# An attention block in float32 on one core: projections, values and scores cut into strips of the TensorE array

## Chip, cores and metric

One core of one Trainium2 chip runs the whole kernel. The metric is device time of one execution in microseconds (us), the median of several runs. One further execution was profiled; its trace is read here.

## What is computed

The input `x` is 4 images of 256 channels and 32 x 32 pixels, all float32. The reference, cut to what matters:

```python
xn = _gn(x)                                   # group norm, 32 groups
qkv = einsum('oc,bcn->bon', w_qkv, xn[:, :128].reshape(B, 128, N))      # N = 1024
q, k, v = heads of 32 channels, 4 heads
attn = softmax(einsum('bhdn,bhdm->bhnm', q, k) * 32 ** -0.5, axis=-1)
out = einsum('bhnm,bhdm->bhdn', attn, v).reshape(B, 128, N)
out = einsum('oc,bcn->bon', w_proj, out)
out = batch_norm(out) * gamma + beta
return x + concatenate([out, xn[:, 128:]], axis=1)
```

## The kernel before

The four images run one after another. An image has 1024 queries in two halves of 512 (`n`) and 1024 keys in eight blocks of 128 (`m`), so 16 steps (`g`), and 64 in all (`s`). All matmuls are float32; in the trace each stands as two records of weight load and two of the matmul, called its two passes below.

In step `s` the engines do this:

- TensorE, `scores(s)` (L495): four matmuls, one per head. A head has 32 channels, so its keys and queries lie on 32 rows, and the four matmuls stand on four different sets of 32 rows of the array, with 128 columns (keys) each. They write to four PSUM banks. PSUM has three pairs of banks for scores; a step uses two, so `scores(s)` first waits until the first half of the exponentials of s-1 has been read out (`exp_done`).
- ScalarE, `exponentials(s)` (L382): two activations, two heads each, when all of `scores(s)` is done, into a ring of 8 steps in SBUF.
- VectorE, `add` (L792): adds the probabilities of the blocks of a half image to `acc`, 7 adds for 8 steps. A ring place is free again when it has been added and weighed.
- TensorE, `weigh(s)` (L510): four matmuls, one per head, of 128 rows (keys) and 32 columns (channels of the head), each to another 32 partitions of one bank.

The order of TensorE's program is written out by hand: in the pass of the loop for `s` stand `scores(s+1)`, `weigh(s-1)` and at most one further group:

- `make_qk` (L474): queries or keys of the next image, 128 rows by 128 columns, 512 columns moving; four per image.
- `make_v` (L481): values of the next image, four blocks of 128 keys, each a matmul with the normalised input as weights and 128 columns moving; two groups per image.
- `project` (L490): the output projection of a half image.
- `sum_up` (L526): sums of `acc` over the keys, four matmuls against ones, 128 rows by 32 columns each.
- averages over channel groups for the group norm (L471), in four steps.

At the start the first queries, keys and values are made before and between the first scores. At the end the last sums (`last_part`, L538) are made in halves of 256 columns, and their reciprocals, a last projection in two pieces (L642), a range check on GpSimd and the batch norm follow. Behind a branch that is not taken with these inputs stands a version of the attention that subtracts maxima.

```python
wait(pe, exp_done, s * 2 - 1)
for h in range(HEADS):
    rows = slice(h * D, (h + 1) * D)
    made = nc.tensor.matmul(ps_s[:, (2 * s + h // 2) % PAIRS, h % 2], ...
made.then_inc(scores_done, 1)
```

Of the kernel before, what the change touches and what calls it, by code (L numbers as in the profile page):

```python
# [11 lines left out]
P = 128  # L12
HEADS = 4
# [3 lines left out]
BANK = 512  # L17
# [10 lines left out]
PAIRS = 3  # L28
# [4 lines left out]
def conv_attention(nc: bass.Bass, x, w_qkv, w_proj, gamma, beta, out):  # L33
# [3 lines left out]
    D = P // HEADS  # L37
# [11 lines left out]
    with ExitStack() as ctx:  # L49
        def sb(name, shape, dt=F32):  # L50
            return ctx.enter_context(nc.sbuf_tensor(name, shape, dt))

        def psum(name, shape):
            return ctx.enter_context(nc.psum_tensor(name, shape, F32))

        def sem(name):
            return ctx.enter_context(nc.semaphore(name))
# [3 lines left out]
        w_T = sb("w_T", [P, 4, P])  # L61
# [15 lines left out]
        xn = sb("xn", [P, N])  # L77
        qk = sb("qk", [P, 2, 2, N])
# [13 lines left out]
        o_n = sb("o_n", [P, BANK])  # L92
        o_last = sb("o_last", [P, BANK])
# [10 lines left out]
        ps_s = psum("ps_s", [P, PAIRS, 2, BANK])  # L104
# [23 lines left out]
        qk_done = sem("qk_done")  # L128
# [22 lines left out]
        proj_done = sem("proj_done")  # L151
# [35 lines left out]
        def wait(eng, semaphore, value):  # L187

            if value > 0:
                eng.wait_ge(semaphore, value)  # L190
# [9 lines left out]
        def qk_steps(b):  # L200

            return QK_FIRST if b == 0 else QK_LATER

        def v_steps(b):

            return V_FIRST if b == 0 else V_LATER
# [13 lines left out]
        def qk_taken(eng, b, i):  # L220


            if b == 0:
                wait(eng, qk_by_dve, (1, 1, 1, 2)[i])
                wait(eng, qk_by_act, (0, 1, 2, 2)[i])
            else:
                wait(eng, qk_by_act, 2 + (b - 1) * 4 + (i + 1))
# [224 lines left out]
        def _(pe):  # L452
# [13 lines left out]
            def group_means(i, j):  # L466
# [4 lines left out]
                nc.tensor.matmul(ps_x[:, 16 * j:16 * j + width], group_avg[:],  # L471
                                 (mv[:, cols, 0], spread[:, cols])[j], start=True, stop=True).then_inc(group_done, 1)

            def make_qk(b, i, dst):  # L474

                j, n = PIECE[i]
                wait(pe, xn_ready, n + 1 if b == 0 else b + 2)
                nc.tensor.matmul(dst, w_T[:, j, :], xn[:, n * BANK:(n + 1) * BANK], start=True,  # L478
                                 stop=True).then_inc(qk_done, 1)

            def make_v(b, n, dst):  # L481

                wait(pe, xn_ready, b + 2)
                for i in range(MC // NH):
                    m = n * MC // NH + i
                    made = nc.tensor.matmul(dst[:, i * P:(i + 1) * P], xn[:, m * P:(m + 1) * P], w_T[:, 2, :],  # L486
                                            start=True, stop=True)
                made.then_inc(v_done, 1)

            def project(f, dst):  # L490

                wait(pe, o_ready, f + 1)
                nc.tensor.matmul(dst, w_T[:, 3, :], o_n[:], start=True, stop=True).then_inc(proj_done, 1)  # L493

            def scores(s):  # L495


                b, g = divmod(s, STEPS)
                n, m = divmod(g, MC)
                if g in (0, MC // NH, MC):  # L500
                    qk_taken(pe, b, (0, MC // NH, MC).index(g) + 1)

                wait(pe, exp_done, s * 2 - 1)
                for h in range(HEADS):
                    rows = slice(h * D, (h + 1) * D)
                    made = nc.tensor.matmul(ps_s[:, (2 * s + h // 2) % PAIRS, h % 2], qk[rows, b % 2, 1, m * P:(m + 1) * P],  # L506
                                            qk[rows, b % 2, 0, n * BANK:(n + 1) * BANK], start=True, stop=True)
                made.then_inc(scores_done, 1)

            def weigh(s):  # L510
# [23 lines left out]
            def last_part(src, cols, dst, start, stop):  # L534


                for h in range(HEADS):
                    made = nc.tensor.matmul(dst[h * D:(h + 1) * D], ones[:], src[:, h, cols], start=start, stop=stop)  # L538
                return made

            for j in range(2):
                group_means(0, j)
                keep_busy(WARM_MEANS[j])
            pe.wait_ge(w_ready, 1)
            make_qk(0, 0, ps_s[:, 0, 0])
            make_qk(0, 1, ps_s[:, 1, 0])
            make_qk(0, 2, ps_o[:])

            scores(0)
            make_qk(0, 3, ps_s[:, 2, 0])  # L550
            make_v(0, 0, ps_s[:, 2, 1])

            pe.wait_ge(var_ready, 1)
            make_v(0, 1, ps_x[:])

            for s in range(B * STEPS):
                b, g = divmod(s, STEPS)
                f = b * NH  # L560
                more = b < B - 1
                if s < B * STEPS - 1:
                    if s == 0:

                        qk_taken(pe, 0, 3)
                        v_taken(pe, 0, 0)
                    scores(s + 1)
# [12 lines left out]
                if b and g == 0:  # L580
                    if b == 2:
                        wait(pe, var_ready, 3)
                    else:
                        v_taken(pe, b, 1)
                    project(f - 2, ps_x[:])
# [3 lines left out]
                if b and g == MC:  # L589
                    if more:  # L590
                        qk_taken(pe, b + 1, 3)
                    else:
                        wait(pe, sums_taken, f)
                    project(f - 1, ps_x[:])
# [6 lines left out]
                if more and g in qk_steps(b):  # L601
                    i = qk_steps(b).index(g)
# [10 lines left out]
                if more and g in v_steps(b):  # L613
                    n = v_steps(b).index(g)
                    if n:
                        v_taken(pe, b + 1, 0)
                    elif b:
                        wait(pe, sums_taken, f + 1)
                    else:
                        qk_taken(pe, 1, 3)  # L620
                    make_v(b + 1, n, ps_x)
# [4 lines left out]
            for s in steps:  # L626
                wait(pe, exp_done, s * 2 + 2)
                for i in range(PIECES):
                    made = last_part(probs[:, s % RING], LAST_COLS[i], LAST_SUMS[i], s == steps[0], s == steps[-1])
# [7 lines left out]
            weigh(B * STEPS - 1)  # L637

            project(last_f - 1, ps_s[:, 2, 1])
            for i, cols in enumerate(LAST_COLS):  # L640
                wait(pe, o_ready, last_f + i + 1)
                nc.tensor.matmul(ps_s[:, 0, 0, cols], w_T[:, 3, :], o_last[:, cols], start=True,  # L642
                                 stop=True).then_inc(proj_done, 1)

            pe.wait_ge(range_known, 1)
            nc.tensor.matmul(ps_s[0:1, 1, 0, 0:B * NH * SC], ones[:, 0:1], in_range[:, 2], start=True,
                             stop=True).then_inc(count_done, 1)

            with pe.If(needs_maxima(pe)):
                with pe.Fori(0, B) as b:  # L650
                    pe.wait_ge(full_xn, b + 1)
                    for j in range(2):
# [3 lines left out]
                        for n in range(NH):  # L656
                            cols = slice(n * BANK, (n + 1) * BANK)
                            made = nc.tensor.matmul(ps_qkv[:, cols], w_T[:, j, :], xn[:, cols], start=True, stop=True)
# [3 lines left out]
                    for m in range(MC):  # L662
                        cols = slice(m * P, (m + 1) * P)
                        made = nc.tensor.matmul(ps_qkv[:, cols], xn[:, cols], w_T[:, 2, :], start=True, stop=True)
                    made.then_inc(full_qkv, 1)
                    with pe.Fori(0, MC) as c:
                        i = b * MC + c
                        pe.wait_ge(full_qkv_taken, b * 3 + 3)
                        pe.wait_ge(full_q, i + 1)
                        for h in range(HEADS):  # L670
                            rows = slice(h * D, (h + 1) * D)
                            for n in range(NH):
                                cols = slice(n * BANK, (n + 1) * BANK)
                                made = nc.tensor.matmul(ps_rows[:, cols], q_chunk[rows, :], k_full[rows, cols],
                                                        start=True, stop=True)
                            made.then_inc(full_scores, 1)
                            pe.wait_ge(full_probs, i * HEADS + (h + 1))
                            for m in range(MC):
                                cols = slice(m * P, (m + 1) * P)
                                made = nc.tensor.transpose(ps_turned[:, cols], e_full[:, cols], ident[:])  # L680
                            made.then_inc(full_turned, 1)
                            pe.wait_ge(full_turned_taken, i * HEADS + (h + 1))
                            for m in range(MC):
                                made = nc.tensor.matmul(ps_o[rows, 0:P], v_T[:, 0, m, rows],
                                                        e_turned[:, m * P:(m + 1) * P], start=(m == 0),
                                                        stop=(m == MC - 1))
# [273 lines left out]
```

## Time and profile before

| what | value |
|---|---|
| median of 3 runs | 208.76 us (208.28 to 208.77) |
| the profiled execution, its own time | 209.08 us |
| its span in the trace | 207.3 us |
| TensorE matmuls busy | 184.9 us, 89% of the span, 1296 records |
| VectorE busy | 167.2 us, 81% |
| ScalarE busy | 155.6 us, 75% |

The span is the time from the first to the last instruction of the trace; the execution's own time has 1.8 us around it. Busy shares of TensorE say little alone, as its matmuls overlap and the ends of their records are modelled; starts are what to compare. The chain of waits follows the work back from the last instruction, at each step to what released it.

### The profile page before, as it was taken

The numbers are of one execution on the slowest core, as the hardware profiler recorded it, in microseconds if no ns is written. First come the engines' busy times: TensorE is split into PE (matmuls) and PEld (weight loads), VectorE is DVE, ScalarE is ACT, GpSimd is POOL, SyncE is SP. The second block draws the span as 40 slices with busy tenths as digits, with TensorE's granted clock in tenths as the row PEclk, the third lists the DMA queues.
The fourth block names the chain that finished last, engine by engine and source line by source line (L and its number), as shares of the span: only waits on it lengthen the run. The fifth ranks groups of instructions, "written<-read, shape, count | busy, mean of one in ns | idle before, by whom it ended". The sixth has DMA issues, their size and how long they took to land.

```text
span 207.3 us, 3271 instructions
## 1 busy us (share of the span) xinstructions
PE 184.9 (89%) x1296; PEld 57.3 (28%) x1296; DVE 167.2 (81%) x169; ACT 155.6 (75%) x185; POOL 8.9 (4%) x19
## 2 busy tenths in 40 slices
PE   4797999999999999999999999999999989999600
PEld 4644312223312222233222222233122122124200
DVE  1387899677999997588898978589987997895875
ACT  2125888788879778887888888878888888884383
POOL 3100050000000000000010000000000000000400
PEclk9999999999999999999999999999999999999955
DMA  5880000000100000000100010000300022005027
GB/s 181 312 367 0 3 0 0 3 0 3 52 5 0 2 21 35 0 2 5 51 0 3 1 52 0 3 2 7 145 6 2 2 73 83 2 25 208 26 104 304
DMA packets 6859, 10.82 MB, mean 52 GB/s; under 512 B 2748, under 2 KB 3260, under 8 KB 6844
## 3 DMA queue, kind: packets, MB, share of 16 engines
q1 hardware_dynamic: 6012, 10.35, 13.4%
q10 hardware_dynamic: 832, 0.26, 0.5%
q8 instruction: 11, 0.18, 0.3%
q14 instruction: 4, 0.03, 0.0%
HBM read 6.29 MB, written 4.25 MB: 51 GB/s over the span
## 4 chain that ended last, share of the span: by engine, by line
PE 72%; ACT 14%; DVE 4%; DMA 4%; issue 2%; POOL 1%; ACTq 1%; POOLq 0%
PE ps_s L506 35%; PE ps_o L522 17%; ACT probs L382 13%; PE ps_x L478 6%; PE ps_x L486 4%; PE ps_x L493 3%; DMA w_rows<-in_L_conv_w_proj 3%; PE ps_x L531 3%; DVE y_sb L937 3%; PE ps_s L478 1%; DMA sums_c<-sums 1%; PE ps_x L471 1%; DVE rec_last L873 1%; PE ps_x L538 1%; PE ps_s L486 0%
## 5 line engine op out<-in xcount | busy, mean ns | idle before, releaser
L382 ACT ACTIVATE probs<-ps_s 128x1024 f32<-128x1024 f32 x128 | 124.1, 1021 | 28.1 <-PE ps_s L506 28.1
L792 DVE TENSOR_TENSOR acc<-acc,probs 128x2048 f32<-128x2048 f32 x46 | 105.1, 2285 | 11.5 <-ACT probs L382 11.1
L506 PE MATMUL ps_s<-qk 32*128 32x512 f32 x512 | 73.0, 639 | 5.7 <-ACT probs L382 3.9
L522 PE MATMUL ps_o<-probs,v_T 128*32 128x512 f32 x512 | 67.9, 604 | 0.0
L506 PEld LDWEIGHTS ps_s<-qk 32*128 32x128 f32 x512 | 20.2, 182 | 51.2 <-ACT probs L382 27.9
L792 DVE TENSOR_TENSOR acc<-probs 128x2048 f32<-128x2048 f32 x8 | 18.3, 2291 | 10.6 <-ACT probs L382 10.6
L522 PEld LDWEIGHTS ps_o<-probs,v_T 128*32 128x32 f32 x512 | 10.3, 108 | 47.8 <-issue 23.3
L709 DVE BATCH_NORM_STATS2 stats<-x_sb 128x6 f32<-128x512 f32 x16 | 10.2, 681 | 4.6 <-DMA x_sb<-in_x 4.6
L478 PE MATMUL ps_x<-xn,w_T 128*128 128x512 f32 x24 | 13.5, 644 | 0.0
L303 POOL TENSOR_TENSOR r<-g_var,half 128x1 f32<-128x1 f32 (+2 forms) x3 | 5.0, 1655 | 101.8 <-DVE g_var L741 101.8
L457 PE MATMUL ps_s<-ident,group_avg 128*128 128x128 f32 x36 | 6.5, 349 | 2.6 <-POOL group_avg L296 2.6
L486 PEld LDWEIGHTS ps_x<-w_T,xn 128*128 128x128 f32 x56 | 6.8, 191 | 5.0 <-issue 5.0
L486 PE MATMUL ps_x<-w_T,xn 128*128 128x128 f32 x56 | 8.0, 286 | 0.0
L341 ACT COPY qk<-ps_x 128x512 f32<-128x512 f32 x12 | 7.1, 588 | 0.9
L531 PE MATMUL ps_x<-acc,ones 128*32 128x512 f32 x56 | 7.3, 592 | 0.0
L493 PE MATMUL ps_x<-o_n,w_T 128*128 128x512 f32 x12 | 6.8, 644 | 0.0
L457 PEld LDWEIGHTS ps_s<-ident,group_avg 128*128 128x128 f32 x36 | 5.9, 253 | 2.6 <-POOL group_avg L296 2.6
L937 DVE TENSOR_TENSOR y_sb<-y_sb,x_sb 128x512 f32<-128x512 f32 x8 | 5.5, 692 | 1.2 <-ACT y_sb L448 1.2
L448 ACT ACTIVATE y_sb<-y_sb,bn 128x512 f32<-128x512 f32 x8 | 5.8, 800 | 1.0 <-DVE bn L904 1.0
L478 PEld LDWEIGHTS ps_x<-xn,w_T 128*128 128x128 f32 x24 | 3.6, 188 | 10.1 <-issue 10.1
L806 DVE TENSOR_TENSOR o_n<-o_raw,rec 128x512 f32<-128x512 f32 x7 | 4.8, 685 | 1.7 <-DMA rec<-rec_d 1.7
L811 DVE BATCH_NORM_STATS2 y_stats<-y_sb 128x6 f32<-128x512 f32 x7 | 4.8, 686 | 0.0
(90 smaller groups left out, 74.9 us busy)
## 6 DMA issues: line engine op xcount, KB each, us to landing
x_sb<-in_x SPq DMA_DIRECT2D x7, 512.0 KB, 8.8
out<-x_sb SPq DMA_DIRECT2D x4, 512.0 KB, 3.0
out<-y_sb SPq DMA_DIRECT2D x8, 256.0 KB, 2.0
rec<-rec_d SPq DMA_DIRECT2D x7, 256.0 KB
x_sb<-in_x SPq DMA_DIRECT2D x2, 256.0 KB, 3.6
w_rows<-in_L_conv_w_qkv ACTq DMA_DIRECT2D x1, 192.0 KB, 3.8
sums_c<-sums SPq DMA_DIRECT2D x8, 8.0 KB
rec_d<-rec_c SPq DMA_DIRECT2D x7, 8.0 KB, 1.4
```

What stands on the lines that cost most here:

```text
L341: nc.scalar.copy(qk[:, b % 2, j, n * BANK:(n + 1) * BANK], src).then_inc(qk_by_act, 1)
L382: nc.scalar.activation(probs[:, s % RING, 2 * p:2 * p + 2], ps_s[:, (2 * s + p) % PAIRS], ACT.Exp, scale=SCALE).then_inc(exp_done, 1)
L457: nc.tensor.matmul(ps_s[:, 0, 0, 0:P], group_avg[:], ident[:], start=True, stop=True)
L478: nc.tensor.matmul(dst, w_T[:, j, :], xn[:, n * BANK:(n + 1) * BANK], start=True, stop=True).then_inc(qk_done, 1)
L486: made = nc.tensor.matmul(dst[:, i * P:(i + 1) * P], xn[:, m * P:(m + 1) * P], w_T[:, 2, :], start=True, stop=True)
L493: nc.tensor.matmul(dst, w_T[:, 3, :], o_n[:], start=True, stop=True).then_inc(proj_done, 1)
L506: made = nc.tensor.matmul(ps_s[:, (2 * s + h // 2) % PAIRS, h % 2], qk[rows, b % 2, 1, m * P:(m + 1) * P], qk[rows, b % 2, 0, n * BANK:(n ...
L522: made = nc.tensor.matmul(ps_o[rows], v_T[:, b % 2, m, rows], probs[:, s % RING, h], start=(m == 0), stop=(m == MC - 1))
L531: made = nc.tensor.matmul(ps_x[h * D:(h + 1) * D], ones[:], acc[:, n, h], start=True, stop=True)
L709: made = nc.vector.bn_stats(stats[:, i, n, :], x_sb[:, t, b, n * BANK:(n + 1) * BANK])
L792: nc.vector.tensor_tensor(acc[:, n], old, probs[:, s % RING], ALU.add).then_inc(add_done, 1)
L937: nc.vector.tensor_tensor(y_sb[:, f, :], y_sb[:, f, :], x_sb[:, 0, b, n * BANK:(n + 1) * BANK], ALU.add)\
```

## The change

Four functions of TensorE's program are written otherwise; what they compute is the same.

- `make_qk`, `project` and the last pieces: one matmul with 128 columns of weights becomes four with 32 columns each, to 32 partitions each. All four read the same moving columns.
- `make_v`: each block of 128 keys becomes four strips of 32 keys.
- `scores`: each head's 128 keys become two strips of 64, so eight matmuls of 32 rows by 64 columns instead of four of 32 by 128; first the lower 64 keys of all heads, then the upper 64. The two strips of a head read the same queries.

The semaphore still goes up once per group, at its last matmul. No other engine's program changes.

```diff
+            STRIPS = [slice(c * D, (c + 1) * D) for c in range(P // D)]
             def make_qk(b, i, dst):
-                nc.tensor.matmul(dst, w_T[:, j, :], xn[:, n * BANK:(n + 1) * BANK], start=True,
-                                 stop=True).then_inc(qk_done, 1)
+                for strip in STRIPS:
+                    made = nc.tensor.matmul(dst[strip], w_T[:, j, strip], xn[:, n * BANK:(n + 1) * BANK], start=True,
+                                            stop=True)
+                made.then_inc(qk_done, 1)
             def make_v(b, n, dst):
                 for i in range(MC // NH):
                     m = n * MC // NH + i
-                    made = nc.tensor.matmul(dst[:, i * P:(i + 1) * P], xn[:, m * P:(m + 1) * P], w_T[:, 2, :],
-                                            start=True, stop=True)
+                    for c, strip in enumerate(STRIPS):
+                        keys = slice(m * P + c * D, m * P + (c + 1) * D)
+                        made = nc.tensor.matmul(dst[strip, i * P:(i + 1) * P], xn[:, keys], w_T[:, 2, :],
+                                                start=True, stop=True)
             def project(f, dst):
-                nc.tensor.matmul(dst, w_T[:, 3, :], o_n[:], start=True, stop=True).then_inc(proj_done, 1)
+                for strip in STRIPS:
+                    made = nc.tensor.matmul(dst[strip], w_T[:, 3, strip], o_n[:], start=True, stop=True)
+                made.then_inc(proj_done, 1)
             def scores(s):
-                for h in range(HEADS):
-                    rows = slice(h * D, (h + 1) * D)
-                    made = nc.tensor.matmul(ps_s[:, (2 * s + h // 2) % PAIRS, h % 2], qk[rows, b % 2, 1, m * P:(m + 1) * P],
-                                            qk[rows, b % 2, 0, n * BANK:(n + 1) * BANK], start=True, stop=True)
+                for c in range(2):
+                    wide = slice(c * P // 2, (c + 1) * P // 2)
+                    keys = slice(m * P + wide.start, m * P + wide.stop)
+                    for h in range(HEADS):
+                        rows = slice(h * D, (h + 1) * D)
+                        made = nc.tensor.matmul(ps_s[wide, (2 * s + h // 2) % PAIRS, h % 2], qk[rows, b % 2, 1, keys],
+                                                qk[rows, b % 2, 0, n * BANK:(n + 1) * BANK], start=True, stop=True)
...
-                nc.tensor.matmul(ps_s[:, 0, 0, cols], w_T[:, 3, :], o_last[:, cols], start=True,
-                                 stop=True).then_inc(proj_done, 1)
+                for strip in STRIPS:
+                    made = nc.tensor.matmul(ps_s[strip, 0, 0, cols], w_T[:, 3, strip], o_last[:, cols], start=True,
+                                            stop=True)
+                made.then_inc(proj_done, 1)
```

On TensorE, in image 0 from the step with the sums to the second group of values, the program before has these rows (line, operation, output and inputs, size of the output, how many; `ps_x` is the bank that projections, sums and values share):

```order
35 L522 MATMUL ps_o<-probs,v_T 32x512 x4
36 L531 MATMUL ps_x<-acc,ones 32x512 x4
37 L506 MATMUL ps_s<-qk 128x512 x4
38 L522 MATMUL ps_o<-probs,v_T 32x512 x4
39 L478 MATMUL ps_x<-xn,w_T 128x512
40 L506 MATMUL ps_s<-qk 128x512 x4
41 L522 MATMUL ps_o<-probs,v_T 32x512 x4
42 L486 MATMUL ps_x<-w_T,xn 128x128 x4
```

With the change the same place reads:

```order
35 L535 MATMUL ps_o<-probs,v_T 32x512 x4
36 L544 MATMUL ps_x<-acc,ones 32x512 x4
37 L519 MATMUL ps_s<-qk 64x512 x8
38 L535 MATMUL ps_o<-probs,v_T 32x512 x4
39 L482 MATMUL ps_x<-xn,w_T 32x512 x4
40 L519 MATMUL ps_s<-qk 64x512 x8
41 L535 MATMUL ps_o<-probs,v_T 32x512 x4
42 L493 MATMUL ps_x<-w_T,xn 32x128 x16
```

Nothing has changed its place; the groups are cut finer, and projections and values now have the size of the weighing and of the sums.

## Rows read from the trace of the kernel before

**Rows 1.** Page, the chain that ended last, by engine and by line.

```profile
PE 72%; ACT 14%; DVE 4%; DMA 4%; issue 2%; POOL 1%; ACTq 1%; POOLq 0%
PE ps_s L506 35%; PE ps_o L522 17%; ACT probs L382 13%; PE ps_x L478 6%; PE ps_x L486 4%; PE ps_x L493 3%; DMA w_rows<-in_L_conv_w_proj 3%; PE ps_x L531 3%; DVE y_sb L937 3%; PE ps_s L478 1%; DMA sums_c<-sums 1%; PE ps_x L471 1%; DVE rec_last L873 1%; PE ps_x L538 1%; PE ps_s L486 0%
```

**Rows 2.** Chain in order of time, quiet steps: start us, length us, what.

```profile
159.24 1.18 PE ps_s L506 x8
...
160.44 1.03 ACT probs L382
...
161.52 1.19 PE ps_s L506 x8
```

**Rows 3.** Busy us by engine in a full and a quiet stretch; granted clock third from last.

```profile
64.20:79.60 15.40, 15.40 (x97) 3.79 (x96) 14.28 (x15) 12.90 (x17) 0.00 (x0) 1.00 0.06 19
...
159.20:166.10 6.90, 6.42 (x50) 1.45 (x50) 6.23 (x7) 5.78 (x7) 0.00 (x0) 1.00 0.03 2
```

**Rows 4.** Chain in order of time, full steps.

```profile
86.40 1.06 PE ps_x L493 x2
87.45 1.07 PE ps_s L506 x8
88.52 1.00 PE ps_o L522 x8
89.52 0.86 PE ps_x L531 x8
...
92.44 1.09 PE ps_x L486 x8
```

**Rows 5.** Groups of instructions: shapes, count | busy us, mean ns | idle before.

```profile
L792 DVE TENSOR_TENSOR acc<-acc,probs 128x2048 f32<-128x2048 f32 x46 | 105.1, 2285 | 11.5 <-ACT probs L382 11.1
...
L478 PE MATMUL ps_x<-xn,w_T 128*128 128x512 f32 x24 | 13.5, 644 | 0.0
...
L486 PE MATMUL ps_x<-w_T,xn 128*128 128x128 f32 x56 | 8.0, 286 | 0.0
L341 ACT COPY qk<-ps_x 128x512 f32<-128x512 f32 x12 | 7.1, 588 | 0.9
...
L493 PE MATMUL ps_x<-o_n,w_T 128*128 128x512 f32 x12 | 6.8, 644 | 0.0
```

**Rows 6.** Records of L506, L522, L531: count, duration ns min/median/max, starts us.

```profile
L506 PE MATMUL ps_s<-qk x512: 587/625/692, 14.4 to 186.5; 32*128 32x512 f32 x171
...
L522 PE MATMUL ps_o<-probs,v_T x512: 592/593/617, 21.9 to 191.8; 128*32 128x512 f32 x171
...
L531 PE MATMUL ps_x<-acc,ones x56: 592/592/592, 43.7 to 176.3; 128*32 128x512 f32 x56
```

**Rows 7.** Timeline of TensorE, narrow windows: start us, length us, engine, line.

```profile
88.91 0.61 PE L522 MATMUL ps_o<-probs,v_T 128*32 128x512 f32 x4
89.34 0.61 PE L531 MATMUL ps_x<-acc,ones 128*32 128x512 f32 x4
...
89.77 0.61 PE L531 MATMUL ps_x<-acc,ones 128*32 128x512 f32 x4
90.31 0.69 PE L506 MATMUL ps_s<-qk 32*128 32x512 f32 x1
```

**Rows 8.** Chain in order of time, the last sums in halves of 256 columns.

```profile
188.07 0.43 PE ps_x L538 x8
```

**Rows 9.** Timeline, windows of 10 and of 30 ns, the last sums.

```profile
187.89 0.38 PE L538 MATMUL ps_x<-probs,ones 128*32 128x256 f32 x1
...
187.89 0.40 PE L538 MATMUL ps_x<-probs,ones 128*32 128x256 f32 x4
```

**Rows 10.** Timeline, last add of image 0 and first load of its sums.

```profile
61.84 2.29 DVE L792 TENSOR_TENSOR acc<-acc,probs 128x2048 f32<-128x2048 f32 x1
...
65.72 0.13 PEld L531 LDWEIGHTS ps_x<-acc,ones 128*32 128x32 f32 x4 [0.30 <-issue]
```

## The prediction

> **What bounds the kernel now.** The chain of waits by engine and line comes first [rows 1]: 72% of the chain is TensorE and 14% ScalarE; the largest links are the scores (L506), the weighing (L522) and the exponentials (L382). The chain in order of time then shows two kinds of step, where a step is one block of 128 keys by 512 queries for four heads.
>
> In a quiet step the chain alternates between scores and the first exponential [rows 2]: scores start at 159.24, the exponential at 160.44, the next scores at 161.52. That is a loop of 2.28 us. Neither engine is full there: TensorE is busy for 6.42 of 6.90 us and ScalarE for 5.78 [rows 3]. `scores(s)` waits for the first half of the exponentials of s-1, and that half waits for all of `scores(s-1)`, so what counts is how long scores take from first weight load to signal.
>
> In a full step the chain never leaves TensorE [rows 4]: scores 1.07, weighing 1.00, and a third group, which is a projection (1.06), the sums of a half image (0.86) or four values blocks (1.09). That makes 3.13, 2.93 and 3.16 us. In a stretch of full steps TensorE is busy for 15.40 of 15.40 us at a granted clock of 1.00 [rows 3].
>
> The counts come from the groups and from the lines' own records [rows 5, 6]. Every program matmul stands as two records, two passes of half the work. So 512 score records are 64 steps; 24 L478 and 12 L493 records are 12 + 6 steps with a projection; 56 L531 records are 7 with sums; 56 L486 records are 7 groups of values, of which one runs at the start, so 6 steps. The remaining 31 of the 62 steps inside the loop are quiet.
>
> **Where the time of a group goes.** The sums are the key row. They make 512 columns in two passes in four strips of 32 columns, the shape of the weighing ahead of them, and cost 0.86 against 1.06 for a projection of the same columns on the whole array [rows 4]. The passes tell why [rows 7]. From the last pass of the weighing to the first of the sums it is 88.91 to 89.34, 0.43, the bare length of a pass. From the last pass of the sums to the first record of the scores, another shape, it is 89.77 to 90.31, 0.54: a change of shape costs 0.11. Also, the first pass behind a change carries its own weight load: a score record takes 692 ns at most and 587 at least, so a load of 128 columns shows 105 ns; a weighing record 617 against 592, so 32 columns show 25; a sums record is always 592, so no load shows [rows 6]. 0.11 and 0.105 together are the 0.2 between 1.06 and 0.86.
>
> **The change, part by part.**
>
> *Projections, 18 steps.* In four strips of 32 they have the shape of the weighing and take the place that sums have now: 1.06 becomes 0.86, 0.20 x 18 = **3.6 us**. These steps stay TensorE's: 3.13 becomes 2.93 at first, what a step with sums takes and bears now.
>
> *Values, 6 steps.* Each of four blocks of 128 keys becomes four strips of 32 keys, so 16 program matmuls of 128 columns instead of 4. The nearest row is the last sums, four strips of 256 columns in two passes in 0.43 us [rows 8]; a pass of 128 columns is half of 0.215, and eight of them make 0.86. 1.09 - 0.86 = 0.23, times 6 = **1.4 us**. The bounds are this 0.86 and what the same rows allow if their 54 ns per record (0.43 over 8) is a limit of handing over and not of the array: 32 records would take 1.72. I take 0.86, because three further records there start within 0.02 us of the first (0.40 against 0.38), 7 ns apart [rows 9].
>
> *Scores, 63 steps on the path.* Four tiles of 32 rows by 128 columns become eight of 32 rows by 64. No row shows that shape. The shape still changes twice per step, so both changes stay. The load that shows shrinks: on the line between 25 ns (32 columns) and 105 (128 columns) 64 columns lie at 52, a gain of 53. Against that, the last tile starts four records later, 4 x 7 = 27 ns. Net 0.027 x 63 = **1.7 us**, in quiet steps (through the loop) and full ones alike. The bounds: 53 with no price for the late start (3.3 us gained), and 27 lost if the two strips of one row group load their weights one after the other (104 ns again, 1.7 us lost). I take the middle: weighing loads four strips over the same rows, and shows only 25 ns.
>
> *Start.* The first three projections already run in one shape; one load of 0.1 goes there, and one more of 0.1 in front of the fourth projection: **0.2 us**.
>
> *Last pieces (L642) and the last projection.* Nothing: the chain at the end goes from the last sums through a reciprocal and a DMA of the sums to GpSimd, and these projections lie beside it.
>
> *What covers the rest.* VectorE's adds take 2.285 us [rows 5], as long as a quiet step of 2.28; at 2.25 they fall behind by 0.03 per step. A half image has 7 adds for 8 steps and the ring holds 8 steps, so this is borne. The tightest place is the end of image 0: the last add ends at 61.84 + 2.29 = 64.13 and the sums that need it load at 65.72 [rows 10], 1.6 us of room, of which shorter steps take under 1. If it went, sums would be late next.
>
> Sum: 3.6 + 1.4 + 1.7 + 0.2 = 6.9 us. The profiled execution took 209.08 us (span 207.3 and 1.8 around it), which gives 202.2; it lies 0.32 above the median 208.76, so the forecast against the median is **201.9 us**.
>
> **Rivals.**
>
> 1. *The two strips of a row group do not run side by side.* Both read the same queries from the same 32 rows, and nothing in the trace has two matmuls on one set of rows and one moving operand at the same time: the weighing's four strips each have another head's probabilities. If the second four tiles waited for the first, scores would cost two further passes, 2 x 0.43 = 0.85 per step, 63 x 0.85 = 53.6 us more, and the kernel 208.8 + 53.6 - 5.2 = **257 us**, slower. It decides early: the other terms give 5.2 us, so from 0.083 us per step above today's scores the kernel is slower. Against it: the weighing runs four streams through the same rows at 0.43 per pass. Chance 0.08.
>
> 2. *Weights of the second strip load behind the first.* The lower bound of the scores: 3.4 us less gain, **205.3 us**. Chance 0.10.
>
> 3. *Handing over limits the values.* 32 records at 54 ns: 1.72 us, 0.63 above today and 0.86 above my figure; times 6, 5.2 us less gain, **207.1 us**. Scores are not touched, as 16 x 54 = 0.86 is the length of their two passes. Chance 0.07. The Trainium skill (TensorE: Matmul & The Clock Gate, Part 1) has a rule for such a limit: with hardware decode off the sequencer spends about 62 ns per MATMUL, which binds where the array's work per matmul is shorter. By it 32 records take 1.98 us (an estimate from that page), and the sum would come to 208.6. The trace speaks against it as a steady rate, with 54 ns per record [rows 8].
>
> 4. *Nothing measurable.* Gains and losses of 2 and 3 together, or the chain of copies and exponentials closing in behind the shorter full steps. Full steps ask ScalarE for two exponentials of 1.03 and a copy or two of 0.6 [rows 2, 5], 2.6 to 3.2 us against 2.90; over several steps it stays under. About **208.5 us**, chance 0.03.
>
> **How the numbers follow.** The forecast has 0.72. With no price for the late start it would be 201.9 - 1.7 = 200.2; I set the low end at 200.0. The high end takes in rival 2 and its neighbourhood, 206.0; above it lie rivals 1, 3 and 4 with 0.18. A measurement of this kernel tells about 0.3% (0.6 us) from no change: faster by more 0.89 (forecast, rivals 2 and 3), within it 0.03, slower 0.08.
>
> **What the profile after would show.** Right: in full steps projections and values at 0.86 in the chain of waits, scores near 1.04, weighing 1.00; quiet loops of 2.25; projection records of 592 ns without a long first one; the first score record near 640 ns. Rival 1: scores near 1.9, or passes over 0.43. Rival 2: scores near 1.10. Rival 3: values over 1. If VectorE's adds stand behind the sums, the cover was misjudged.

## The result and the profile after

The changed kernel takes 202.78 us in the median (202.10 to 204.44, 4 runs) against 208.76 of before (208.28 to 209.67, 4 runs). The ratio is 0.972, with a 95% interval of 0.965 to 0.979. The forecast was 201.9 with a range of 200.0 to 206.0. The profiled execution took 202.88 us, with a span of 201.1, against 209.08 and 207.3.

The chain of waits in order of time, full steps of the changed kernel (start us, length us, what; the scores are L519 now, the weighing L535, the sums L544, the projection L501 and the values L493):

```profile
83.13 0.86 PE ps_x L501 x8
83.99 1.04 PE ps_s L519 x16
85.03 1.00 PE ps_o L535 x8
86.03 0.86 PE ps_x L544 x8
...
88.93 0.87 PE ps_x L493 x32
```

Against [rows 4] the projection went from 1.06 to 0.86, the values from 1.09 to 0.87 and the scores from 1.07 to 1.04; weighing and sums kept their 1.00 and 0.86. A full step takes 2.90 to 2.91 us, whichever group is in it.

The same view in quiet steps, to be held against [rows 2]:

```profile
155.50 1.20 PE ps_s L519 x16
...
156.72 1.03 ACT probs L382
...
157.79 1.20 PE ps_s L519 x16
```

Here nothing was gained: the loop was 2.28 us and is 2.29 to 2.30. Although the weights are loaded sooner, the exponential starts 1.22 us after the scores, where it was 1.20 before. From record starts in ns, median over the steps from the sixth on: 1209 before, 1223 after, and the loop without further waits 2286 and 2298.

The records of the scores and of two strip groups, as in [rows 6] (durations ns min/median/max):

```profile
L519 PE MATMUL ps_s<-qk x1024: 587/598/639, 13.7 to 180.3; 32*64 32x512 f32 x171
...
L482 PE MATMUL ps_x<-xn,w_T x96: 592/592/593, 33.6 to 118.9; 128*32 128x512 f32 x96
...
L493 PE MATMUL ps_x<-w_T,xn x224: 272/273/273, 16.5 to 135.5; 128*32 128x128 f32 x112
```

The longest score record is 639, so a load of 64 columns shows 639 - 587 = 52 ns, the value taken from the line between 25 and 105. No record of the projections or values inside the loop is longer than the shortest by more than 1 ns, so their loads don't show.

Busy time by engine in a stretch of full steps after (granted clock third from last):

```profile
64.81:73.51 8.70, 8.70 (x105) 1.96 (x107) 8.63 (x7) 7.26 (x10) 0.00 (x0) 1.00 0.03 4
```

TensorE still sets the pace, but VectorE is now busy for 8.63 of 8.70 us; in [rows 3] it was 14.28 of 15.40.

**How much of the difference is the change's.** The two profiled executions differ by 6.2 us. Some of it lies ahead of the first changed instruction. The chain at the start, of before:

```profile
1.28 6.16 DMA w_rows<-in_L_conv_w_proj
...
7.48 0.66 PE ps_o L463 x4
...
11.67 0.67 PE ps_s L478
```

and after:

```profile
2.65 3.78 PE ps_s L457 x16
6.43 0.85 PE ps_o L463 x4
...
11.01 1.02 PE ps_s L482 x5
```

In the execution before, the weights arrived at 7.43 and TensorE waited for them; after, they were there in time. The first projection starts 0.66 us sooner, and the program ahead of it is the same. So some 5.5 us is the change's. The loads of the scores, first to last, bound the stretch in between:

```profile
L506 PEld LDWEIGHTS ps_s<-qk x512: 181/182/184, 14.4 to 186.1; 32*128 32x128 f32 x171
```

```profile
L519 PEld LDWEIGHTS ps_s<-qk x1024: 127/130/132, 13.7 to 179.9; 32*64 32x64 f32 x171
```

From the start of the first load to that of the last it is 171.65 us before and 166.14 after, 5.5 less. This stretch is free of the start's luck, and the experiments below are compared by it too. The end, from the last of these loads to the end of the span, is 21.2 before and 21.3 after: the last pieces changed nothing, as forecast.

### The profile page after: what moved, and what is told of

It reads as the page before. It is cut to its first block, busy times and chain, and to the rows that moved or that the text cites. A ratio compares the mean times of both kernels' runs of the same rounds, so it can differ in the third digit from the quotient of the medians.

```text
span 201.1 us, 4979 instructions
## 1 busy us (share of the span) xinstructions
PE 178.7 (89%) x2150; PEld 51.5 (26%) x2150; DVE 167.0 (83%) x169; ACT 153.6 (76%) x185; POOL 8.9 (4%) x19
## 4 chain that ended last, share of the span: by engine, by line
PE 74%; ACT 15%; DVE 4%; issue 2%; POOL 2%; DMA 1%; ACTq 0%; POOLq 0%
PE ps_s L519 35%; PE ps_o L535 18%; ACT probs L382 14%; PE ps_x L482 5%; PE ps_x L493 3%; PE ps_x L544 3%; DVE y_sb L952 3%; PE ps_x L501 3%; PE ps_s L457 2%; PE ps_s L482 1%; DMA sums_c<-sums 1%; DVE rec_last L888 1%; PE ps_x L471 1%; PE ps_x L551 1%; PE ps_s L493 0%
## 5 line engine op out<-in xcount | busy, mean ns | idle before, releaser
L519 PE MATMUL ps_s<-qk 32*64 32x512 f32 x1024 | 71.4, 612 | 6.7 <-ACT probs L382 6.6
L535 PE MATMUL ps_o<-probs,v_T 128*32 128x512 f32 x512 | 68.0, 604 | 0.0
L519 PEld LDWEIGHTS ps_s<-qk 32*64 32x64 f32 x1024 | 15.3, 129 | 54.3 <-ACT probs L382 41.2
L535 PEld LDWEIGHTS ps_o<-probs,v_T 128*32 128x32 f32 x512 | 10.3, 108 | 51.1 <-ACT probs L382 40.6
L482 PE MATMUL ps_x<-xn,w_T 128*32 128x512 f32 x96 | 12.5, 592 | 0.0
L457 PE MATMUL ps_s<-ident,group_avg 128*128 128x128 f32 x36 | 7.0, 366 | 2.7 <-POOL group_avg L296 2.7
L493 PE MATMUL ps_x<-w_T,xn 128*32 128x128 f32 x224 | 7.4, 273 | 0.0
L493 PEld LDWEIGHTS ps_x<-w_T,xn 128*32 128x32 f32 x224 | 6.4, 110 | 3.6 <-issue 3.6
L544 PE MATMUL ps_x<-acc,ones 128*32 128x512 f32 x56 | 7.3, 592 | 0.0
L501 PE MATMUL ps_x<-o_n,w_T 128*32 128x512 f32 x48 | 6.2, 592 | 0.0
L482 PEld LDWEIGHTS ps_x<-xn,w_T 128*32 128x32 f32 x96 | 3.1, 110 | 7.2 <-issue 7.2
```

The costliest lines, as they stand in the source:

```text
L457: nc.tensor.matmul(ps_s[:, 0, 0, 0:P], group_avg[:], ident[:], start=True, stop=True)
L482: made = nc.tensor.matmul(dst[strip], w_T[:, j, strip], xn[:, n * BANK:(n + 1) * BANK], start=True, stop=True)
L493: made = nc.tensor.matmul(dst[strip, i * P:(i + 1) * P], xn[:, keys], w_T[:, 2, :], start=True, stop=True)
L501: made = nc.tensor.matmul(dst[strip], w_T[:, 3, strip], o_n[:], start=True, stop=True)
L519: made = nc.tensor.matmul(ps_s[wide, (2 * s + h // 2) % PAIRS, h % 2], qk[rows, b % 2, 1, keys], qk[rows, b % 2, 0, n * BANK:(n + 1) * BAN ...
L535: made = nc.tensor.matmul(ps_o[rows], v_T[:, b % 2, m, rows], probs[:, s % RING, h], start=(m == 0), stop=(m == MC - 1))
```

## Experiments

The forecast of 6.9 is 1.4 above 5.5, and the quiet loops say where. Below, the signal (the semaphore's step at the end of a group) is read by the start of the first exponential, counted in ns from the first weight load of the scores and taken as a median over the steps from the sixth on. Two things had to be told apart. Does the scores' part give its 1.7 us or only some 0.6? And why does the signal come later though the load is shorter? Theory A: the eight tiles free TensorE 27 ns sooner but signal 14 ns later. Within it, A1: every tile of a group puts the signal off, by some 15 ns; A2: two strips on the same rows hold each other up; A3: the 64-column shape itself is late.

**Scores whole again, the rest of the change kept** (e1_scores_whole), against the changed kernel:

```diff
-                for c in range(2):
-                    wide = slice(c * P // 2, (c + 1) * P // 2)
...
+                for h in range(HEADS):
...
+                    made = nc.tensor.matmul(ps_s[:, (2 * s + h // 2) % PAIRS, h % 2], qk[rows, b % 2, 1, m * P:(m + 1) * P],
...
```

> The change without its part on the scores: projections and values in strips, scores again as four tiles of 128 columns. Theory A (the strips of the scores free TensorE 27 ns sooner but signal 14 ns later): against the changed kernel full steps get 27 ns longer and quiet loops go from 2.298 back to 2.285; 35 x 0.027 - 27 x 0.0125 = 0.6 us slower than the change, some 203.7 us, 5.0 below the kernel before. Rival, the strips of the scores give what was forecast (1.7 us): 204.8.

Measured: 203.18 us against 208.34 of before on the same chip, ratio 0.974 (0.971 to 0.978). The stretch from first to last load of the scores is 166.7 us, 0.6 above the change. The chain shows both halves of it, a full step and a quiet loop:

```profile
64.03 1.07 PE ps_s L515 x8
65.10 1.00 PE ps_o L531 x8
66.09 0.86 PE ps_x L482 x8
...
155.13 1.19 PE ps_s L515 x8
...
156.33 1.03 ACT probs L382
...
157.41 1.19 PE ps_s L515 x8
```

The scores take 1.07 again, while the quiet loop is back at 2.28. Projections and values in strips alone bring 171.65 - 166.73 = 4.9 us. Theory A holds; the 1.7 us do not.

**Scores in strips alone** (e2_scores_alone), against the kernel before:

```diff
-                for h in range(HEADS):
...
-                    made = nc.tensor.matmul(ps_s[:, (2 * s + h // 2) % PAIRS, h % 2], qk[rows, b % 2, 1, m * P:(m + 1) * P],
...
+                for c in range(2):
...
+                    wide = slice(c * P // 2, (c + 1) * P // 2)
...
```

> The scores in strips alone, projections and values whole as before. Theory A: full steps 3.096 and 2.898 (27 ns less), quiet loops 2.298 (12 ns more), in sum 0.6 us below the kernel before, 208.2. Rival (the forecast's term): 1.7 us below, 207.1.

Measured: 207.72 us against 208.34, ratio 0.9970 (0.9941 to 0.9999), 0.6 us. The stretch is 171.0, 0.6 below before. In the chain the scores of full steps are 1.04 and the projection between them is still whole, and the quiet loop is 2.30:

```profile
66.62 1.00 PE ps_o L526 x8
67.61 1.05 PE ps_x L478 x2
68.67 1.04 PE ps_s L510 x16
...
159.48 1.20 PE ps_s L510 x16
...
160.70 1.03 ACT probs L382
...
161.78 1.20 PE ps_s L510 x16
```

By the times the gain lies between 0.0 and 1.2 us: hardly clear of no change, and below the 1.7 that was forecast. That it is 0.6 the trace tells more closely than the times.

**Only the lower 64 keys** (x1_four_lower) **and only heads 0 and 1** (x2_two_heads), four tiles of 64 columns each from the fourth step on:

```diff
-                for c in range(2):
...
+                if s < 3:
+                    tiles = [(h, c) for c in range(2) for h in range(HEADS)]
+                else:
+                    tiles = [(h, 0) for h in range(HEADS)]
...
```

In the second the last of these lines reads:

```diff
+                    tiles = [(h, c) for h in range(2) for c in range(2)]
```

> From the fourth step on only the lower 64 keys of each block get new scores (four tiles of 32 rows by 64 columns, one per head); the upper 64 keep what an earlier step left there. It leaves out half of the scores, so its time is read by the start of the first exponential after the first weight load of the scores. Theory A1 (the signal is put off by some 15 ns per tile of the group): 1156 ns. Theory A2 (two strips on the same rows hold each other up, 36 ns): 1156 as well. Theory A3 (tiles of 64 columns are 36 ns later whatever their number): 1192.

> From the fourth step on only heads 0 and 1 get new scores (four tiles again, two strips each on the same rows with the same queries); heads 2 and 3 keep what an earlier step left. Half of the scores is left out. Theory A1 (count): 1156 ns from first weight load to first exponential. Theory A2 (sharing rows and queries): 1192. Theory A3 (shape): 1192, and then the run with the lower strips shows 1192 too.

The timeline of the first, load of the scores and first exponential behind it (start us, length us, engine, line):

```profile
153.46 0.21 PEld L521 LDWEIGHTS ps_s<-qk 32*64 32x64 f32 x8 [1.05 <-ACT probs L382]
...
154.62 1.94 ACT L382 ACTIVATE probs<-ps_s 128x1024 f32<-128x1024 f32 x2 [0.29 <-PE ps_s L521]
```

and of the second:

```profile
153.22 0.21 PEld L521 LDWEIGHTS ps_s<-qk 32*64 32x64 f32 x8 [1.04 <-ACT probs L382]
...
154.37 1.94 ACT L382 ACTIVATE probs<-ps_s 128x1024 f32<-128x1024 f32 x2 [0.29 <-PE ps_s L521]
```

1156 ns in both, as A1 said. (Half of the scores is left out, so their times, 200.23 and 199.99 us in a single run each, are not compared.) Four tiles that share rows and queries in pairs signal as early as four on separate rows, so A2 is out; and 64-column tiles are not late in themselves, so A3 is out. Eight against four tiles is 1223 - 1156 = 67 ns, 17 per tile.

**Sixteen tiles** (x3_sixteen), four strips of 32 keys per head:

```diff
-                for c in range(2):
...
-                    wide = slice(c * P // 2, (c + 1) * P // 2)
+                tiles = [(h, c) for c in range(4) for h in range(HEADS)]
...
+                    wide = slice(c * 32, (c + 1) * 32)
...
```

> The change with the scores in four strips of 32 keys per head, sixteen tiles. Theory A1: the first pass starts with 27 ns of load, 455 ns to the second, and the signal is 629 + 15 x 15 ns later: 1309 ns to the first exponential, quiet loops of 2.38 us. TensorE is free for the next shape after 27 + 854 + 15 x 7 + 90 = 1075 ns, against 1044. If the number of tiles does not matter (A3), about 1200 and loops of 2.27.

```profile
158.97 0.24 PEld L518 LDWEIGHTS ps_s<-qk 32*32 32x32 f32 x32 [1.16 <-ACT probs L382]
...
160.30 1.94 ACT L382 ACTIVATE probs<-ps_s 128x1024 f32<-128x1024 f32 x2 [0.47 <-PE ps_s L518]
```

1329 ns, quiet loops of 2.405 us, and 208.48 us in a single run (before on that chip: 207.85). The stretch is 170.7, so 4.5 of the change's 5.5 us are gone. The load shows 27 ns less than with eight tiles and the signal is 106 later, so eight more tiles cost 133, again 17 each; the 15 ns of the expectation was a little low. TensorE is free for the next shape after 1083 ns, against 1045.

**By head** (e4_by_head): both strips of a head behind each other, one signal.

```diff
...
+                tiles = [(h, c) for h in range(HEADS) for c in range(2)]
...
```

> The change with the eight tiles of the scores in the order of the heads (both strips of a head behind each other), one signal. Theory A1: nothing changes, 1223 ns and 2.298 us. Theory A2, if strips on the same rows hold each other up by being neighbours in the program: the second pass starts later, over 1223.

1222 ns, loops of 2.297, 202.15 us in a single run (before on that chip: 207.85). The order does not matter, as A1 said.

**Two signals** (e3_two_signals): by head, with one more signal behind heads 0 and 1.

```diff
-                wait(act, scores_done, s + 1)
+                wait(act, scores_done, 2 * s + 1)
...
                 for p in range(2):
+                    if p:
+                        wait(act, scores_done, 2 * s + 2)
...
+                tiles = [(h, c) for h in range(HEADS) for c in range(2)]
...
+                    if (h, c) == (1, 1):
+                        made.then_inc(scores_done, 1)
                 made.then_inc(scores_done, 1)
```

> The change with the strips of the scores in the order of the heads, and a signal after heads 0 and 1 (fourth of eight tiles) as well as at the end, so that the first exponential waits for four tiles alone. If every tile of a group puts the signal off by some 15 ns (theory A1), the first exponential starts 1156 ns after the first weight load instead of 1223, quiet loops are 2.23, and the kernel is 27 x 0.067 = 1.8 us faster than the change, about 201.2. If two strips on the same rows hold each other up (theory A2), 1192 ns, 2.27 and 202.2. If a signal comes only when all tiles in flight are done, nothing: 203.

Measured: 200.99 us against 208.34, ratio 0.962 (0.959 to 0.966), the fastest version here that computes all scores. The stretch is 164.3 us, 1.8 below the change. The exponential starts 1156 ns after the first load:

```profile
154.07 1.13 PE ps_s L520 x16
...
155.23 1.03 ACT probs L384
...
156.31 1.13 PE ps_s L520 x16
```

The loop is 2.23 us, 0.067 shorter, and 27 such loops make the 1.8. VectorE's adds of 2.285 us are longer than this loop and cost nothing here. A signal behind the fourth tile comes as early as when there are only four, although four more are under way.

**Two signals, whole tiles** (e6_whole_two_signals), against the kernel before:

```diff
+                    if h == 1:
+                        made.then_inc(scores_done, 1)
                 made.then_inc(scores_done, 1)
```

(with ScalarE's waits as above)

> The kernel before with a signal after the second of the four whole tiles of the scores as well as at the end. Theory A1: 1209 minus two tiles of 15 ns, 1179 ns from first weight load to first exponential, quiet loops 2.255 instead of 2.285; full steps as before (3.12, 2.925). So the signal alone is worth 27 x 0.03 = 0.8 us, and the narrow weights another 23 ns per quiet loop on top of it (1156).

1176 ns, loops of 2.251, 207.18 us in a single run against 207.69; the stretch is 170.7, 1.0 below before. Two tiles fewer are 33 ns, 17 per tile once more, now with 128-column tiles.

**Mixed** (e5_mixed), against the changed kernel: strips of the scores in full steps (and in the four with averages), whole tiles in quiet ones.

```diff
+                if full_step(s - 1):
+                    shapes = [(h, slice(c * P // 2, (c + 1) * P // 2)) for c in range(2) for h in range(HEADS)]
+                else:
+                    shapes = [(h, slice(0, P)) for h in range(HEADS)]
...
```

> Strips of the scores in full steps only, four whole tiles in quiet ones. Theory A: full steps as in the change (2.90, 2.91), quiet loops 2.285 as before, 27 x 0.0125 = 0.3 us below the change, at the bound of what can be told by time; the trace shows it by the loop's length. Rival (something else lengthened the quiet loops): they stay at 2.298.

Measured: 202.19 us, ratio 0.971 (0.966 to 0.975), the stretch 165.85, 0.3 below the change. Its quiet loop is 2.286, its full steps 2.90. As expected; by time alone it can't be told from the change.

**Values in pieces of 64 columns** (x4_values_64), twice the records:

```diff
...
+                    for half in range(2):
...
+                            cols = slice(half * P // 2, (half + 1) * P // 2)
+                            made = nc.tensor.matmul(dst[strip, i * P + cols.start:i * P + cols.stop], xn[:, keys],
+                                                    w_T[:, 2, cols], start=True, stop=True)
```

> The change with every strip of the values in two pieces of 64 columns: 32 program matmuls and 64 records per group of values instead of 16 and 32. If the array alone sets the pace, the group stays near 0.9 us (sixteen passes of 53 to 56 ns), 14 ns per record, and a step with values 2.93. If records are handed over at no more than one in 27 ns (the pace in the changed kernel), 1.7 us and 3.8; with one in 54 ns, 3.5 us.

```profile
49.72 0.89 PE ps_x L495 x64
```

64 records in 0.89 us, 14 ns each: handing over has room beyond what the change asks (32 in 0.87). The run took 204.52 us (a single one, against 207.69); its scores began 1.3 us later than in the changed kernel, and its stretch is 166.4, 0.3 above it.

## Why the forecast was right, and where it was not

*Projections.* Forecast 3.6 us for 18 steps at 0.20. A step with a projection went from 3.122 to 2.899; less the 0.027 of its scores that is 0.196, 18 times 3.5 us. Right, and for the reason given. The last pass of the weighing and the first of a projection, before and after:

```profile
85.79 0.61 PE L522 MATMUL ps_o<-probs,v_T 128*32 128x512 f32 x4
86.33 0.70 PE L493 MATMUL ps_x<-o_n,w_T 128*128 128x512 f32 x1
```

```profile
82.52 0.61 PE L535 MATMUL ps_o<-probs,v_T 128*32 128x512 f32 x4
82.95 0.61 PE L501 MATMUL ps_x<-o_n,w_T 128*32 128x512 f32 x4
```

The way from one to the other is 0.43 instead of 0.54, so no change of shape stands between them, and the first record is 592 ns instead of 697, so no load shows. That is 0.11 and 0.105, the two parts of the 0.2.

*Values.* Forecast 1.4, measured 3.155 to 2.913, less 0.027, is 0.215 per step and 1.3 in six. Rival 3 is out: 27 ns per record here, and 14 in the run with 64-column pieces, 28 per program matmul. The Trainium skill (TensorE: Matmul & The Clock Gate, Part 1) has about 62 ns per MATMUL with hardware decode off; this kernel goes below that, and the measurement decides.

*Scores, the step that failed.* The prediction said: net 0.027 in 63 steps, "in quiet steps (through the loop) and full ones alike", 1.7 us. In full steps it was exact: steps with sums went from 2.925 to 2.898. In quiet ones the loop became 0.012 longer. Taken alone, the part gave 0.6 us. The load that shows was priced rightly, 52 ns, and so was the time until TensorE takes the next shape, 1071 to 1045 ns from the first load. The last record of the scores also starts 26 ns sooner, 529 ns after the first load against 555. But the exponential follows that record after 694 ns, where it was 654. From the last record that is waited for it takes 634 ns with two tiles, 654 with four (of 128 or of 64 columns), 694 with eight and 762 with sixteen: some 10 ns per tile on top of the 7 between the starts. What was mis-sized is the price of four more tiles in the signal: I took 7 ns per tile, the distance of their starts, where the runs show 17, in three pairs (4 to 8 tiles of 64 columns, 2 to 4 of 128, 8 to 16 with the load taken off). Four tiles more are then 67 ns late against 53 gained, 14 ns worse, which is what the quiet loops show. I had used the time until TensorE is free as if it were the time until the signal; the first bounds full steps, the second quiet loops.

*Rivals 1, 2 and 4.* Two strips on the same rows with the same queries run side by side: 16 records of the scores pass in 1.04 us. Their weights do not load one after the other, as 52 ns show. The chain of copies did not close in on the shorter full steps, though VectorE, at 8.63 of 8.70 us, has nothing left over a stretch of them. It catches up in the step without an add, where it then sits idle for 2.20 us:

```profile
84.28 2.29 DVE L807 TENSOR_TENSOR acc<-probs 128x2048 f32<-128x2048 f32 x1 [2.20 <-ACT probs L382]
```

The tightest place, the end of image 0, held with 0.9 us of room (last add done at 62.46, its sums load at 63.35), where it was 1.6.

*Start.* Forecast 0.2; from the first scores to the second it is 4.074 to 3.974, 0.1 less. The 0.66 us ahead of it belongs to the arrival of the weights.

The 1.4 us between 6.9 and the measured 5.5 are thus 1.1 of the scores and 0.1 each of projections, values and start. That the range held owes something to luck: its high end was drawn for rival 2, and a miss of 1.1 us from another cause fell into it. The medians, moreover, differ by 6.0 us and not by 5.5; the other 0.5, which brings the measured time closer to the forecast, is accounted for by nothing in it, and where it lies no run shows.

## What to carry to other kernels

A matmul on the whole array that stands between groups of narrow strips costs its weight load and a change of shape on top of its passes; cut into the neighbours' shape it costs the passes alone, here 0.2 us of 1.06. Cutting finer is not free where someone waits for the end of the group: each tile put the signal off by 17 ns. So count both the time until TensorE is free and the time until the signal, use the one that the step's chain goes through, and signal as soon as the part that the next engine needs is done.

## What the runs showed of the hardware that was not expected

- The signal of a group comes later by 17 ns for every further tile, whether the tiles share rows or not and whether they have 64 or 128 columns (4 to 8 tiles, 67 ns; 2 to 4, 33); only some 7 ns of it are the distance of the starts. The Trainium skill (TensorE: Matmul & The Clock Gate, Part 3) gives some 4 ns per tile for issuing and 4.7 per tile for the tail at the semaphore; the runs here show about twice their sum, so the measurement decides. What happens in the remaining 10 ns no run here shows, nor whether it goes by tiles or by the two records that each of them has.
- A signal inside a group is not held back by later tiles: behind the fourth of eight it came after 1156 ns, as with four alone.
- The start differs from execution to execution: the first scores' load lies between 12.7 and 15.0 us in the profiled executions of these kernels, although the programs ahead of the first projection are the same. Differences of under 2 us between two profiles need a stretch that leaves the start out.
